# The weighted adjacency of every row block by 32x32 transposes and DMA, with another opening and junction of the two halves

**Profile.** How to read it: one execution, slowest core, us unless ns; L and a number is a source line. 1 busy time by engine, 2 the same in 40 slices (tenths; PEclk the granted TensorE clock), 3 DMA queues, 4 the chain that set the end, 5 groups by cost and what they waited for, 6 DMA issues and landing times.

```text
span 2357.7 us, 55085 instructions
## 1 busy us (share of the span) xinstructions
PE 2311.5 (98%) x19286; PEld 2126.9 (90%) x19286; DVE 1850.1 (78%) x4624; ACT 1453.6 (62%) x3309; POOL 931.4 (40%) x963
## 2 busy tenths in 40 slices
PE   9999999999999999997899999999999999999998
PEld 8888888888888888886899999999999999999998
DVE  6777787777777788776679778687787786977867
ACT  5889999898899889886343343434433434334343
POOL 3322333223323332120354545445454545454544
PEclk9999999999999999999899999999999999999999
DMA  7456665655556656562212122121130211212201
GB/s 192 111 141 156 166 154 144 159 138 123 140 142 167 167 140 157 144 161 82 75 30 74 20 55 56 23 62 41 26 86 8 77 35 31 74 20 54 57 15 35
DMA packets 228098, 220.42 MB, mean 93 GB/s; under 512 B 122864, under 2 KB 168432, under 8 KB 227824
## 3 DMA queue, kind: packets, MB, share of 16 engines
q1 hardware_dynamic: 227312, 215.84, 36.4%
q10 hardware_dynamic: 512, 1.05, 0.2%
HBM read 78.39 MB, written 25.17 MB: 44 GB/s over the span
## 4 chain that ended last, share of the span: by engine, by line
PE 46%; DVE 4%; issue 2%; POOL 1%; SPq 0%; DMA 0%; ACT 0%; DVEq 0%; POOLq 0%
PE b_ps_mixed L1159 12%; PE b_ps_rows L1159 12%; PE b_ps_mixed L1190 11%; PE ps_scores_or_u L39 8%; PE b_ps_t L1134 1%; PE b_ps_t L1172 1%; DVE z_or_y L1459 1%; PE ps_scores_or_u L1149 1%; DVE x_or_mixed L1424 1%; DVE b_bn_m L1431 1%; DVE x_res_or_z L1341 0%; DVE b_at L1404 0%; SPq L990 0%; POOL b_rstd_x L1043 0%; DVE b_full L1395 0%
## 5 line engine op out<-in xcount | busy, mean ns | idle before, releaser
L617 ACT ACTIVATE a_probs<-a_probs,a_neg_max 128x512 f32<-128x512 f32 x768 | 554.7, 724 | 56.1 <-DVE a_neg_max L774 43.0
L471 PE MATMUL a_ps_probs_t<-ident,a_probs 128*128 128x128 f32 x3072 | 461.8, 273 | 5.0 <-ACT a_probs_t L610 3.1
L471 PEld LDWEIGHTS a_ps_probs_t<-ident,a_probs 128*128 128x128 f32 x3072 | 370.0, 140 | 88.7 <-issue 15.6
L1079 POOL TENSOR_TENSOR b_rows<-b_full,b_rows 128x384 fp32r<-128x384 f32 x256 | 279.4, 1091 | 323.9 <-ACT b_rows L1259 321.9
L610 ACT ACTIVATE a_probs_t<-a_ps_probs_t 128x512 f32<-128x512 f32 x592 | 351.1, 593 | 63.9 <-PE a_ps_probs_t L471 63.6
L460 PE MATMUL ps_scores_or_u<-a_stack 128*128 128x512 f32 x768 | 337.6, 440 | 3.7 <-DMA a_stack<-a_qk_src 2.2
L1259 ACT ACTIVATE b_rows<-b_full 128x384 fp32r<-128x384 f32 x256 | 134.4, 525 | 326.9 <-DVE b_full L1395 326.1
L774 DVE CUSTOM_DVE_ANT_0 a_probs<-ps_scores_or_u,neg_adj_or_x 128x512 f32<-128x512 f32 x384 | 261.1, 685 | 90.6 <-PE ps_scores_or_u L460 83.9
L774 DVE CUSTOM_DVE_ANT_0 a_probs<-ps_scores_or_u,a_neg_adj_odd 128x512 f32<-128x512 f32 x384 | 260.8, 685 | 82.3 <-PE ps_scores_or_u L460 80.6
L394 POOL TENSOR_TENSOR x_or_mixed<-x_or_mixed,x_res_or_z 128x384 f32<-128x384 f32 x60 | 61.1, 1018 | 452.0 <-DVE x_or_mixed L725 452.0
L1065 POOL TENSOR_TENSOR b_at_diag<-b_at,masks 128x256 fp32r<-128x256 f32 x256 | 201.5, 808 | 88.6 <-DVE b_at L1404 86.8
(11 more groups left out here) (158 smaller groups left out, 5830.8 us busy)
## 6 DMA issues: line engine op xcount, KB each, us to landing
a_stack<-a_qk_src SPq DMA_DIRECT2D x760, 128.0 KB, 2.6
adj_or_delta<-in_adj_dram SPq DMA_DIRECT2D x16, 1024.0 KB, 9.5
x_or_own<-in_x_dram SPq DMA_DIRECT2D x16, 768.0 KB, 7.2
x_res_or_z<-in_x_dram SPq DMA_DIRECT2D x16, 768.0 KB, 5.1
x_dram<-x_or_mixed SPq DMA_DIRECT2D x64, 192.0 KB, 2.5
b_h_full<-b_u SPq DMA_DIRECT2D x384, 32.0 KB, 2.0
out_dram<-z_or_y SPq DMA_DIRECT2D x64, 192.0 KB, 1.9
b_adj_even<-in_adj_dram SPq DMA_DIRECT2D x8, 1024.0 KB, 5.6
```

Source lines behind the costliest of these rows:

```text
L471: last = nc.tensor.transpose(ps_probs_t[u % 2][:, cols(k)], probs[:, u % 4, cols(k)], ident[:, :])
L617: act.activation(probs[:, n % 4, :], probs[:, n % 4, :], ACT.Exp, scale=-1.0, bias=neg_max[:, n:n + 1], accum_out=row_sum[:, par, r, h:h + ...
L1079: pool.tensor_tensor(rows[:, m, 1, r, :], full[:, k % 4, :], rows[:, m, 0, r, :].bitcast(F32), ALU.subtract).then_inc(rows_lo, 1)
```

**Timings so far.**

- Median of 3 runs: 2359.35 us (2359.32 to 2360.67)
- The profiled execution: its time, its span: 2359.46 us, 2357.7 us
- Mean granted TensorE clock: 0.996 of 2.4 GHz
- TensorE busy: 2311.5 us, 98%
- VectorE busy: 1850.1 us, 78%
- ScalarE busy: 1453.6 us, 62%
- GpSimd busy: 931.4 us, 40%

**Computes.**

```python
h = relu(layernorm(x))
x = x + attention(h, adj)      # 12 heads of 32; q, k, v projections
                               # scores/sqrt(32) + beta*adj, masked where adj == 0, softmax, times v
h = relu(layernorm(x))
for l in range(2):             # directed graph convolution
    u = h @ h.T / sqrt(384)
    delta = softmax(u) * adj
    attn = delta / (delta.sum(-1) + 1e-10)
    hl, hs, hr = h @ wl.T + bl, h @ ws.T + bs, h @ wr.T + br
    ctx = (attn * upper) @ hl + diag(attn) * hs + (attn * lower) @ hr
    h = relu(layernorm(ctx) * g + b)
out = x + h
```

**Modification.**

1. All four row blocks of `delta` go by 32x32 transposes, in place, and by two sets of twelve DMAs (`hop_weights(e, 0)` and `(e, 1)`) and two of four copies (`stay_weights`). TensorE's `transpose_delta` is gone.
2. ScalarE scales x1 (`scale_x`) and rectifies y, and GpSimd adds x1 to y, in place of VectorE. In the last step the last two row blocks stay on VectorE.
3. Opening: x comes in four row blocks, small constants go by ScalarE's queue, there are fewer warm-up matmuls, and the first four scores are computed from the unstacked parts, in four matmuls each.
4. Junction: the first three similarity blocks and their transposes are put between the last steps of attention, the first adjacency is loaded during attention, and the next one after the first step's hops. The weight chunks follow the projections one place earlier.
5. A mix takes its diagonal weights in the third and fourth place, and the first mix waits for one split fewer at its start.

```diff
@@ convolution, SyncE
-            def hop_weights(e):
-                sp.wait_ge(streamed, e * 2 + 2)
-                sp.wait_ge(h_lo_ready, e * C + C)
+            def hop_weights(e, pair):
+                sp.wait_ge(blocked, e * R + 2 * pair + 2)
+                sp.wait_ge(at_lo, e * R)
+                if pair == 0:
+                    sp.wait_ge(h_lo_ready, e * C + C)
+                else:
+                    sp.wait_ge(u_mm, e * R + R)
+                    sp.wait_ge(u_neg, e * R + R)
                 for b_in, b_out in HOPS:
-                    sp.dma_start(hopped_weights[cols(b_out, HB), :, :].rearrange("p r (k q) -> p r k q", k=R)
...
+                    sp.dma_start(square_blocks(landed_weights(pair), cols(b_out, HB), b_in),
+                                 square_blocks(delta[:, 2 * pair:2 * pair + 2, :], cols(b_in, HB), b_out)
+                                 ).then_inc(hopped[pair], 16)
             def pair(i, leading, following):
                 for s in range(STEPS):
                     e = i * STEPS + s
+                    hop_weights(e, 0)
                     if s == 0 and leading:
                         store(i - 1, 1, True)
                     if s == STEPS - 1:
                         store(i, 0, following)
-                    hop_weights(e)
+                    hop_weights(e, 1)
+                    if s == 0 and not leading:
+                        sp.wait_ge(wt_mm, len(CHUNKS))
+                        load_adj(1, 1)
                     if following and s >= 2:
-                        sp.wait_ge(delta_ready, e * R + R)
-                        sp.sem_inc(settled_sp, 1)
                         load_adj(i * 2 + s, s - 2)
-            load_adj(0, 0)
...
-            sp.wait_ge(wt_mm, len(CHUNKS))
-            load_adj(1, 1)
@@ convolution, TensorE
-                    if k in AT_AFTER:
-                        transpose_delta(e, AT_AFTER[k])
                     if k in chunks:
                         transpose_chunk(chunks[k])
-            def transpose_delta(e, r):
-                pe.wait_ge(delta_ready, e * R + r + 1)
-                pe.wait_ge(h_lo_ready, e * C + C)
-                for k in range(R):
-                    last = nc.tensor.transpose(ps_t[r % 2][:, cols(k)], delta[:, r, cols(k)], ident[:, :])
-                last.then_inc(at_mm, 1)
...
-                blocks += [(side, r, at_diag[:, r, side, :, :]) for side in (LEFT, RIGHT)]
+                blocks[2:2] = [(side, r, at_diag[:, r, side, :, :]) for side in (LEFT, RIGHT)]
@@ convolution, ScalarE
+                act.wait_ge(hopped[r // 2], (e + 1) * len(HOPS) * 16)
+                act.wait_ge(stayed, (e * 2 + r // 2 + 1) * (P // HB))
+                if r == 0:
+                    act.wait_ge(mixed_mm, e * R)
+                act.activation(at[:, r, 0], landed_weights(r // 2)[:, r % 2, :].rearrange("p (k q) -> p k q", k=R),
                                ACT.Copy).then_inc(at_hi, 1)
+            def scale_x(i, q, r):
...
+                act.activation(z[:, r], x1[q][:, r], ACT.Identity, scale=rstd_x[:, r:r + 1],
+                               bias=shift_x[:, r:r + 1]).then_inc(z_ready, 1)
...
                     for k, (r, m) in enumerate(PRODUCTS):
-                        if k == 8:
-                            stay_weights(e)
                         if m != SELF:
                             split_rows(e, SPLIT.index((r, m)))
-                        if k in AT_AFTER:
-                            split_weights(e, AT_AFTER[k])
+                        if k in STAY_AFTER:                    # {1: 0, 3: 1}
+                            stay_weights(e, STAY_AFTER[k])
+                        for r_hi in HI_AFTER.get(k, ()):       # {7: (0, 1)}
+                            split_weights(e, r_hi)
...
                     split_weights(e, 2)
                     split_weights(e, 3)
+                    if nxt:
+                        for r in range(R):
+                            scale_x(*nxt, r)
                     if s < STEPS - 1 or following:
                         features(e + 1, i, (s + 1) % STEPS)
@@ convolution, VectorE
-            def stream_weights(e, r):
+            def block_weights(e, r):
                 dve.wait_ge(delta_ready, e * R + r + 1)
-                dve.wait_ge(u_mm, e * R + R)
-                dve.wait_ge(u_neg, e * R + R)
-                nc.vector.transpose(u_sb[:, r - 2, :], delta[:, r, :]).then_inc(streamed, 1)
+                nc.vector.transpose(delta[:, r, :], delta[:, r, :]).then_inc(blocked, 1)
...
                     weigh(i, e, q, 2)
+                    block_weights(e, 0)
+                    block_weights(e, 1)
                     weigh(i, e, q, 3)
@@ convolution, GpSimd
+            def add_x1(i, q, r):
+                pool.wait_ge(y_rectified, i * 2 * R + q * R + r + 1)
+                pool.tensor_tensor(y[:, r], y[:, r], x1[q][:, r], ALU.add).then_inc(y_done, 1)
@@ attention, SyncE: opening and the last graph
-            sp.dma_start(x_norm[:, :, :], x_v[0]).then_inc(x_in, 16)
+            for r in range(R):
+                sp.dma_start(x_norm[:, r], x_v[0][:, r]).then_inc(x_row_in[r], 16)
...
+                    if not nxt:
+                        for j in range(HG):
+                            sp.wait_ge(stack_in[1][j], NB * PER_HEAD)
+                        sp.dma_start(hand_over.qk_or_adj[:, 0, :, :].bitcast(F32), adj_v[0]
+                                     ).then_inc(hand_over.adj_loaded, 16)
@@ attention, TensorE
-        WARM_UP = [36, 12]
+        WARM_UP = [22, 6]
...
+            def unstacked_scores(n):
+                t, r, h = unit(n)
+                for k, (q, key) in enumerate(STACKED):
+                    last = nc.tensor.matmul(ps_scores[n % 2][:, :], first_qk[cols(h, HD), q, cols(r)],
+                                            first_qk[cols(h, HD), key, :],
+                                            start=(k == 0), stop=(k == len(STACKED) - 1))
+                last.then_inc(scores_mm, 1)
...
+            def next_similarities(n):
+                if n == 0:
+                    pe.wait_ge(h_hi_ready, NB * C + C)
+                    pe.wait_ge(h_lo_ready, NB * C + C)
+                    pe.wait_ge(shifted, NB * UN - 1)
+                    similarity_block(nc, hand_over, 0, h_part, C, U_FIRST_BLOCK[0] * P, N).then_inc(hand_over.u_mm, 1)
+                elif n == 1:
+                    pe.wait_ge(shifted, NB * UN)
+                    similarity_block(nc, hand_over, 1, h_part, C, U_FIRST_BLOCK[1] * P, N)
+                elif n == 4:
+                    next_transposes(1)
+                    similarity_block(nc, hand_over, 2, h_part, C, U_FIRST_BLOCK[2] * P, N)
```

More of the change, by code:

```diff
@@ L160, in attention_phase @@
         x_in, x_res_in, adj_in = sem("a_x_in"), sem("a_x_res_in"), sem("a_adj_in")
+        x_row_in = [sem(f"a_x_row_in{r}") for r in range(R)]
         neg_steps, neg_ready = sem("a_neg_steps"), sem("a_neg_ready")
@@ L269, in stack_group @@
                 ring = (par + t) % 2
+                if b == 0 and t == 2:
+                    sp.wait_ge(scores_mm, HG)
+                    for j in range(HG):
+                        sp.wait_ge(stack_in[0][j], PER_HEAD)
                 for j in range(HG):
@@ L448, in v_bank_free, with next_transposes @@
                     pe.wait_ge(qk_lo, c * 2 * G + r)
+            def next_transposes(r):
+                for k in range(U_FIRST_BLOCK[r]):
+                    pe.wait_ge(hand_over.u_copied, k + 1)
+                    last = nc.tensor.transpose(ps_scores[r % 2][:, cols(k)], probs[:, k, cols(r)], ident[:, :])
+                last.then_inc(hand_over.u_mm, 1)
+            def next_similarities(n):
[10 more added lines that the diff above has]
+                    similarity_block(nc, hand_over, 2, h_part, C, U_FIRST_BLOCK[2] * P, N)
             def body(b, par, prev, cur, nxt):
@@ L564, in _ @@
                     project_v(r, ch)
-            walk(pe, body)
[L566 to L570, removed]
+                if r == 1:
+                    pe.wait_ge(qk_hi, 2)
+                    pe.wait_ge(qk_lo, 2)
+                    for n in range(2):
+                        unstacked_scores(n)
+            walk(pe, body)
+            next_transposes(2)
         @block.scalar
@@ L632, in weights_hi @@
                 act.activation(w_hi[:, m], w_raw[m], ACT.Copy, scale=W_SCALE[m]).then_inc(w_hi_ready, 1)
-            for m in range(3):
-                weights_hi(m)
+            for m, v in enumerate((bq, bk)):
+                act.dma_start(bias_qk[:, m, :], v.rearrange("(t p) -> p t", p=P),
+                              allow_slow_non_contiguous=True).then_inc(consts_in, 16)
+            act.dma_start(bias_v[:, :], bv.partition_broadcast(P)).then_inc(consts_in, 16)
+            act.dma_start(neg_beta[:, :], beta.partition_broadcast(P)).then_inc(consts_in, 16)
+            weights_hi(0)
             for ch in range(C):
                 relu_h(0, ch)
+            for m in (1, 2):
```

(60 more changed lines are left out.)

254 lines of the change are left out of this document (144 added, 110 removed).

**Outcome.** Run time went up by 4.4%.

| | before | changed |
|---|---|---|
| Median | 2360.01 us (2359.32 to 2361.37, 4 runs) | 2462.66 us (2460.21 to 2474.39, 4 runs) |
| The profiled execution: its time, its span | 2359.46, 2357.7 us | 2461.25, 2459.5 us |
| Mean granted TensorE clock | 0.996 | 0.977 |

The ratio is 1.0444, with a 95% interval of 1.041 to 1.0478: the changed kernel is slower by 4.4%, 103 us. 2316 us were forecast, faster by 1.9%.

The account below looks back on a forecast made before the run. TensorE was taken to set the pace in the second half, so work leaving it shortens the kernel if its replacement lands in time. Gains of 28 + 14 + 4 + 2 - 5 = 43 us gave 2316 us, range 2302 to 2332 us.

Parts of the forecast that it names:

- 28 us for the transposes taken off TensorE: Second half, 32 steps: eight 128x128 transposes of the weighted adjacency leave TensorE, 0.88 us less a step, 28 us gained.
- 5 us taken back for late hops: Steps: second set of hops lands near the third mix's start, ScalarE's x1 scaling may delay the next features; 5 us lost.
- The rival: Every step: second set lands late, TensorE waits 1.5 us before the third mix, 48 us, 2364 us; chance within 0.2%: 0.03.
- 14 us at the junction: Junction: TensorE's stops of 6.0 us before the second projection and 5.0 us before the third mix go; 14 us with clock.
- 4 us in the opening: Opening: first heads skip the stacking DMA's wait, x comes by rows, three scores take three matmuls more; 4 us net gained.
- 2 us at the end: End: the four residual additions, 2.0 us on VectorE, are shared out; 2 us gained.

**Why the prediction was wrong.**

**The main cause.** Two sets of twelve hops per step (small DMAs that move 32x32 squares of the weighted adjacency) in place of one, all issued by SyncE, cost far more than the eight TensorE transposes that the second set replaced. SyncE issues a hop every 0.65 us, so in the 15 steps in which y of one graph is stored and x1, attention's result of another, is loaded, the two sets and these eight DMAs keep it busy for 20 us. One set now goes out ahead of the loads of x1: the last of them was issued 22.0 us into the step instead of 16.9 us, and the second set of weights landed after the second mix had ended. TensorE then stopped 5 us for the next graph's features, 75 us in all, and ran 4.3 of the 6.8 us behind such a stop at 1.2 GHz. In the other steps VectorE's queue was held by the late weights, and TensorE waited 33 us for the low parts of the features. With the transposes of row blocks 0 and 1 put back on TensorE, so that each step had one set again, the kernel took 2354.8 us instead of 2462.7 us; opening, junction, end and the work given to ScalarE and GpSimd stayed as changed. With three DMAs in place of twelve in the second set alone, the other squares left unmoved, it took 2423.4 us, and with three in both sets 2368.5 us: cutting the later set gave 39 us, cutting the one ahead of x1's loads as well another 55 us.

**What bounds the kernel.** That TensorE sets the pace in the second half held for the kernel before (98% busy). It doesn't follow that each microsecond taken off it shortens the kernel.

**28 us for the transposes taken off TensorE.** The prediction took 0.88 us a step as gained, as long as the work that replaces the transposes lands in time. This step failed as a term of gain. The 0.88 us were saved where they stood: with both sets cut to three DMAs the mixes started 25.0 instead of 25.9 us into a step without x1. But the last feature transposes started at 32.5 us as before, held by the low parts from VectorE. Of the two kinds of steps without x1 one kept 0.5 us, the other nothing, and even that kernel took 2368.5 us. The weights now came later to GpSimd, and beside its work on their diagonal VectorE took 1.17 us for a pass that took 0.60 us with the transposes back on TensorE, and 1.82 instead of 1.37 us for two low parts. There the same feature transposes started at 32.0 us, with the mixes at 26.0 us. That this overlap is the reason is read from rows and not shown by a run.

**5 us taken back for late hops.** This term was sized far too small. The prediction placed the second set close to the start of the third mix, which is about where it landed in a step with x1 (31.8 us into the step; the third mix started after 32.1 us in the kernel before). It missed two things. The loads of x1 now stand behind the first set, 5 us later, and the normalisation of x1 hangs on them; and a late weight holds up whatever is behind it in the order of ScalarE and VectorE. It named the scaling of x1 as such work, and gave it no size; the moments of the first mix are another. It also left out that a stop brings a stretch at the lower clock: in the 30 full steps that is about 38 us, an estimate from the 76 us in which TensorE was busy at 1.2 GHz, beside 94 us of added stops. Together the last 31 steps and the end took 111 us more than before, where the prediction had 28 - 5 + 2 = 25 us less.

**The rival.** The prediction's strongest way to the other side was that the second set lands late in every step and TensorE waits 1.5 us before the third mix, 48 us in all, which gives 2364 us. Late it was in every step, but the stops came before the features ahead of the third mix; only the last step waited there, 3.0 us. It knew nothing of the late loads of x1. Slower by over 0.2% had a chance of 0.03, and so had the 0.2% around the old time, in which 2364 us lies.

**Was it the move of x1's work to ScalarE?** Hardly. With x1 scaled on VectorE instead, ahead of the weights, the kernel took 2457.6 us, 5 us less. With one set of hops TensorE waits 1.5 us for x1 in 15 steps, 23 us. There ScalarE stands idle for 3.5 us between the weights and the scaling and waits for GpSimd's shift, and GpSimd for the moments of x1: they were put two products later in VectorE's order and start 23.6 us into the step instead of 20.9 us. These steps are why opening and junction leave so little, 2354.8 against 2359.9 us: of the 12.9 us won until the second step the full steps with x1 take back 14 us, and those of the kind s = 2 give 5 us.

**14 us at the junction, 4 us in the opening.** Both were too high. (In the opening it isn't three scores but four that take three matmuls more each: 764 scores in place of 768 come from the stacked parts.) The second step began 9.7 us sooner, 12.9 us with one set of hops. The product of probabilities at 1090.45 us in the kernel before came at 1087.86 us, so the opening gave 2.6 us and the junction 7.1 us. At the junction the stops of 6.0 and 5.0 us went, but the first weight chunk waited 3.2 us for its own load, three others 1.0 to 1.4 us each for VectorE, and the features 2.2 us for ScalarE; the junction step took 59.2 us against 59.6, with its first similarities 9.3 us sooner.

**2 us at the end.** The span ended 7.5 us after the last mix in place of 8.5 us, so 1.0 us; but the last step waited 3.0 us for its diagonal weights, by the second set again.

**Issue or traffic?** With the stores of y and the loads of x1 given to ScalarE's queue, no transfer fewer, the kernel took 2402.3 us, 60 us less, and a hop landed 2.0 us after its issue, as ever. More than half of what is left above the kernel before lies in the steps without x1, in which this changed nothing: they stay 25 us longer in all. By the Trainium skill, DMA: Bandwidth & Descriptors, section "Issuing engines are not separate DMA queues", issuing from several engines saves only the time of the sequencer that issues, which it calls usually small relative to the DMA. The first part agrees with the trace; the second doesn't here, as 12 hops take 7.8 us to issue and the last lands 2.0 us later.

Left open: whether the change would gain with the stores and loads issued ahead of both sets, which wasn't tried. With both sets at three DMAs, x1 scaled on VectorE and its moments back in their old place, the kernel took 2384.2 us, 16 us more than with both on the changed kernel's places: TensorE then waited 21 us for diagonal weights. The part of the lower clock is an estimate and wasn't isolated by a run.

**What to carry to other kernels.**

Before work goes from a full engine to DMAs, add up the issue time of the queue over a whole step, with all that it issues anyway, and ask what stands behind the new DMAs in that queue: here twelve small DMAs of 7.8 us displaced loads that had nothing to do with them. Time freed on the pacing engine counts only up to the next chain that ends beside it, and the work that was moved can make that chain longer. And one late arrival in an engine's fixed order delays all that follows, so read what comes behind the wait, not only what waits.

**What the runs showed of the hardware.**

- A stop of TensorE of 4.85 us was followed by 6.8 us with a mean granted clock of 0.68; eight feature transposes then took 1.97 us where such a group took 1.09 us in the same kernel behind a stop of 2.2 us. With the stores on ScalarE's queue no wait in the full steps was longer than 2.7 us, and the mean clock was 0.993.
- Issue of a 32 KB hop between partitions took 0.65 us of SyncE's queue (7.79 us for twelve), longer than the 0.43 us for a load of 192 KB in the same step.
- VectorE's pass over 128x384 that applies the gain (`z_or_y<-x_or_mixed,b_mv_m,b_gain_row`) took 1.16 to 1.17 us in all 16 cases of the changed kernel in which GpSimd worked on the diagonal weights beside it, and 0.62 us in the 48 in which GpSimd had no more than a 128x1 operation. Not every pass suffers: the split of the weights (`b_at<-probs_or_u,b_at`) took 0.68 to 0.69 us in 62 cases beside the same work of GpSimd.
